# A two-layer transformer kernel: six expert-tile steps moved from the token choice to the sums and norms

## The edit

The tables of `(1, 0)` are made at the end of that group's routing, as for all other groups, and the first three gathers are issued at the start of the next stage. Step -1 (the transpose of the first tile) comes at its start, and steps 0 to 4 are placed at the sums and norms. The rounds 1 to 4 hold no steps any more; round 5 and the place `1pv` hold one fewer. GpSimd and ScalarE no longer take part in the sums of the first two chunks of that group: VectorE does all four tiles of each.

```diff
+def rows_by_pool(l, g, c):
+    return 0 if (l, g) == (0, 1) and c < 2 else BY_POOL
...
     (1, 0): {
-        "round1": 1, "round2": 1, "round3": 1, "round4": 1, "round5": 2, "gates0": 1, "gates1": 1, "0max": 1, "0pT": 1, "0pv": 1,
-        "1max": 1, "1exp": 1, "1pT": 1, "1pv": 2, "routing0": 2, "routing1": 1, "routing2": 1, "routing3": 2, "routing4": 1,
+        "start": 1, "sum1": 1, "sum2": 1, "sum3": 1, "ln0": 1, "ln1": 1, "round5": 1, "gates0": 1, "gates1": 1, "0max": 1, "0pT": 1,
+        "0pv": 1, "1max": 1, "1exp": 1, "1pT": 1, "1pv": 1, "routing0": 2, "routing1": 1, "routing2": 1, "routing3": 2, "routing4": 1,
...
 GpSimd, combine(of), and ScalarE, weigh(l, g, of):
+                    if rows_by_pool(l, g, c) == 0:
+                        continue
...
 GpSimd, layer1_attention(g, tiles):
+                if g == 1:
+                    first_tiles(1, 0)
                 tiles("start")
...
                 deviation(0, GT // 2, GT, LN_EPS)
-                if g == 1:
-                    first_tiles(1, 0)
                 tiles("ln1")
...
 VectorE, routing(l, g, k):
-                elif k == (10, 16)[l] and (l, g) != (1, 0):
+                elif k == (10, 16)[l]:
                     tables(l, g, b + 3)
...
 VectorE, layer1_attention(g, tiles):
-                combine(0, g, (0,))
+                combine(0, g, (0,), rows_by_pool(0, g, 0))
                 tiles("sum0")
-                combine(0, g, (1,))
+                combine(0, g, (1,), rows_by_pool(0, g, 1))
...
                 variance(0, half, GT)
-                if g == 1:
-                    tables(1, 0, 3)
                 tiles("ln1")
```

## The program it belongs to

```
x = x + attention0(layernorm(x))          # 4 x 1024 tokens of 128, rotary, full softmax
x = x + experts0(layernorm(x))            # top 2 of 8 experts (352 wide) + one shared expert
x = x + attention1(layernorm(x))          # gates * (compressed 256 blocks, 64 chosen tokens, windows of 32),
                                          # then its own norm
x = x + experts1(layernorm(x))            # top 2 of 8 experts (512 wide), jittered softmax weights
```

## Where the time went without the edit

| what | us |
| --- | --- |
| median of three runs (955.02 to 966.97) | 964.6 |
| the profiled execution | 965.51 |
| its span | 963.7 |
| TensorE busy | 790.0 |
| VectorE busy | 595.9 |
| GpSimd busy | 411.7 |
| ScalarE busy | 299.0 |

### One profiled run, no edit

The page is one execution under the profiler, slowest core; times in us unless marked ns, Lnnn a source line. Parts: engine busy times, 40 slices in busy tenths (PEclk is TensorE's granted clock), DMA queues, the critical chain, the costliest instruction groups (busy, mean ns, idle before and its releaser), DMA issues.

```text
span 963.7 us, 17670 instructions
## 1 busy us (share of the span) xinstructions
PE 790.0 (82%) x5680; PEld 694.5 (72%) x5681; DVE 595.9 (62%) x1637; ACT 299.0 (31%) x725; POOL 411.7 (43%) x407
## 2 busy tenths in 40 slices
PE   5999977998998789678778676398898798699990
PEld 2676745775888789576778675378888788699990
DVE  5456658754654866476855758868468667554343
ACT  2324431232443233134333331333234333121211
POOL 2111120104426463366535662445337556366652
PEclk9999989999999899899999997598999999799996
DMA  8000012002326354742224454313246565788754
GB/s 288 1 1 1 1 44 61 12 19 62 104 64 184 104 163 104 239 120 66 75 67 124 124 139 142 84 55 113 83 123 185 172 192 164 247 237 247 227 167 136
DMA packets 89821, 114.20 MB, mean 119 GB/s; under 512 B 10896, under 2 KB 64016, under 8 KB 89360
## 3 DMA queue, kind: packets, MB, share of 16 engines
q1 hardware_dynamic: 79760, 92.75, 32.0%
q0 software_dynamic: 9984, 20.47, 7.9%
HBM read 96.66 MB, written 16.52 MB: 117 GB/s over the span
## 4 chain that ended last, share of the span: by engine, by line
PE 55%; DVE 23%; DMA 7%; ACT 5%; issue 5%; POOL 4%; SPq 1%; DVEq 0%; POOLq 0%; ACTq 0%
PE PS L792 16%; PE PS L784 7%; PE PS L883 5%; PE PS L907 5%; PE PS L896 3%; PE PS L854 3%; PE PS L920 3%; DVE act_g L1448 3%; DMA home<-tile_y,home_at 2%; DMA tile_x<-rows,token_at 2%; DVE stats L1463 2%; PE PS L955 2%; DMA normedT<-home 2%; DVE X L1777 2%; POOL rstd L664 1%
## 5 line engine op out<-in xcount | busy, mean ns | idle before, releaser
L792 PE MATMUL PS<-tile_xT,weights_mem 128*128 128x128 f32 x2184 | 299.8, 285 | 43.1 <-DVE act_g L1448 33.2
L792 PEld LDWEIGHTS PS<-tile_xT,weights_mem 128*128 128x128 f32 x2184 | 280.0, 200 | 53.9 <-issue 45.4
L653 POOL DMA_INDIRECT home<-tile_y,home_at x156 | 160.9, 1031 | 253.8 <-ACT tile_y L1193 194.0
L633 POOL DMA_INDIRECT tile_x<-rows,token_at x156 | 157.5, 1009 | 126.0 <-DVE home_at L1622 58.5
L784 PE MATMUL PS<-expert_mem,hidT 128*128 x1092 | 154.4, 283 | 3.4 <-DVE hidT L1451 1.9
L784 PEld LDWEIGHTS PS<-expert_mem,hidT 128*128 128x128 f32 x1092 | 139.4, 198 | 5.7 <-issue 5.3
L1448 DVE SCALAR_TENSOR_TENSOR act_g<-act_g,PS 128x384 f32<-128x384 f32 (+1 forms) x117 | 69.5, 594 | 83.9 <-ACT act_g L1206 83.4
L1206 ACT ACTIVATE act_g<-PS 128x384 f32<-128x384 f32 (+1 forms) x117 | 61.4, 525 | 142.4 <-PE PS L792 141.8
L1451 DVE SCALAR_TENSOR_TENSOR hidT<-act_g,PS 128x384 f32<-128x384 f32 (+1 forms) x117 | 70.0, 598 | 10.8 <-PE PS L792 6.9
L1193 ACT ACTIVATE tile_y<-PS 128x128 f32<-128x128 f32 x117 | 32.5, 278 | 118.5 <-PE PS L784 118.5
L883 PE MATMUL PS<-attention_mem 128*128 128x512 f32 x128 | 64.5, 631 | 4.8 <-ACT attention_mem L1193 4.8
(11 more groups left out here) (240 smaller groups left out, 1100.1 us busy)
## 6 DMA issues: line engine op xcount, KB each, us to landing
weights_mem<-in_wg SPq DMA_DIRECT2D x78, 256.0 KB
weights_mem<-in_wu SPq DMA_DIRECT2D x78, 256.0 KB
weights_mem<-in_wg SPq DMA_DIRECT2D x78, 176.0 KB
weights_mem<-in_wu SPq DMA_DIRECT2D x78, 176.0 KB
rows<-routed SPq DMA_DIRECT2D x4, 1024.0 KB, 6.0
normedT<-home SPq DMA_DIRECT2D x16, 256.0 KB, 4.5
routed<-home SPq DMA_DIRECT2D x16, 256.0 KB, 5.4
tile_x<-rows,token_at POOLq DMA_INDIRECT x156
```

Source lines behind the costliest of these rows:

```text
L633: pool.indirect_dma_start(tile_x[:, t % X_BUFS, :], None, rows[l][g], bass.IndirectOffsetOnAxis(ap=token_at[:, n % 2, t:t + 1], axis=0)).t ...
L653: pool.indirect_dma_start(home[l][g], bass.IndirectOffsetOnAxis(ap=home_at[:, n % 2, t:t + 1], axis=0), tile_y[:, t % Y_BUFS, :], None).th ...
L792: mm = nc.tensor.matmul(bank(tile_banks(alone, c % 2)[m], j * P, (j + 1) * P), weights_mem[:, c % W_BUFS, m, j * P:(j + 1) * P], tile_xT[: ...
```

## Measured

Slower: a run takes 0.69% more time than it did.

Over 20 runs the changed kernel takes 969.84 us at the median (962.88 to 974.1), beside 962.64 us of 20 runs of the kernel before: a ratio of 1.0069, with a 95% interval of 1.0049 to 1.0089. By this ratio the change makes the kernel about 6.6 us slower; the two medians lie 7.2 us apart. The execution profiled after has a span of 966.9 us.

A forecast was written before the change was run, and what follows sets the result against it. No single engine was taken to set the end, but a chain through several, mostly VectorE's. About 12.5 us gained behind nearly cancelled 10 to 12 us more in front, giving 963 us, range 951 to 973.

The forecast's parts named there:

- The gain behind: Token choice and end of attention: five tile steps fewer save some 9.5 us, one step fewer another 3, about 12.5 together.
- The five tiles in front: Sums and norms: five tile steps put 7 us on VectorE's chain, two passes of 0.69 us each, besides new waits.
- the list of new waits in front: Sums and norms: first gather must land before first tile, VectorE awaits half-clock products at each step; 3 to 5 us.
- the tables: Start of the stage: moving ahead of the first load gives back about the 1.5 us that VectorE's extra sums cost.
- the extra sums: First two chunks: VectorE's two extra sums in each, twice, cost 1.5 us at 0.37 us each.
- The strongest way to the other side: Front stage: TensorE at half clock, three products take 6 us a tile, not 3; second-half norms wait; kernel takes 975 us.

## Afterwards

### Why the prediction was wrong

The forecast was "practically no change" at 963 us. The kernel became slower by 0.69%, to 969.84 us, and the interval of 0.49 to 0.89% leaves no change out, though the time lies inside the forecast's range of 951 to 973. The forecast set 10 to 12 us more in front, at the sums and norms, against a gain of about 12.5 us behind them. In the traces the front grew by 17.4 us (the gate logits, VectorE's operation that ends the stage, come 47.7 us behind the issue of the stage's first load instead of 30.3), and the gain behind was 13.5.

**The main cause is a collision of VectorE and GpSimd that the change brought about.** With the first three gathers gone from their old place, GpSimd's sum of norms and output bias (4.51 us) starts right behind the norms, beside VectorE's routing weights. One VectorE operation on two SBUF tensors then takes 5.3 us instead of 0.29, and the gate logits, for which TensorE's products are ready at 645.2 us, come at 649.2. Side by side on one chip the changed kernel took 969.44 us, the same with GpSimd's sum moved out of the way 965.0, and with VectorE's weights moved instead 964.64: 4.4 to 4.8 us of a loss of about 6.5. In an earlier comparison moving the sum was worth less, 967.99 beside 969.84 us. The gate logits came 3.4 to 4.5 us earlier in the three traces that keep the moved steps and lack the collision.

The Trainium skill, in "SBUF — State Buffer", section "SBUF: two separate sides", says that VectorE and GpSimd share a port pair as an exclusive lock: a VectorE operation with two SBUF inputs and a GpSimd operation that reads SBUF exclude each other, and the later one waits out the earlier. The trace agrees that one of the two bears it all: GpSimd's sum took 4.51 us with the collision and 4.54 before the change, so it lost nothing, and VectorE's operation took 5.0 us more. It doesn't show the order, as VectorE's operation is recorded from 641.96 us and the sum from 642.61. VectorE operations with one input (a reciprocal of 0.35 us before, the maxima of the token choice at 1.22 us) ran beside the same sum at their usual times.

Point by point:

- **The gain behind, forecast at 12.5 us from six steps fewer in the token choice and at the end of attention: right.** From the gate logits to the end of attention the trace went from 94.2 to 80.7 us, 13.5 less: 10.7 up to the first maxima of the attention scores (9.5 forecast) and 2.8 behind them (3 forecast).
- **The five tiles in front, forecast as 7 us of VectorE's work and 3 to 5 us of new waits: about right in sum, and partly by luck.** Without the collision the logits came 43.2 to 44.0 us behind the load's issue, where they had come at 30.3: 12.9 to 13.7 us, against 10 to 12 forecast. With the first two tiles alone in front they came at 35.7. The waits were under-sized: with GpSimd's sum moved, VectorE's waits between the first sum and the logits add up to 12.3 us, where they had been 5.5. The two largest in the changed kernel were 3.4 us for the first tile's gate and 6.1 us for the third, whose products stood behind TensorE's gate products.
- **The step that failed is the list of new waits in front.** It held the first gather and TensorE's products, and so only what VectorE waits for through signals. It left out what GpSimd would do once it was free of three gathers: a VectorE operation held for 5.0 us, which delays the logits by 3.4 to 4.5 us and which no semaphore shows. Its size for the other waits was too small as well, 3 to 5 us against 6.8.
- **Also missed: the tables were not free, and the extra sums nearly were.** The tables that say which token goes to which slot were to go ahead of the first load and give back the 1.5 us that VectorE's extra sums would cost. In fact VectorE was still making them until the first sum began, 5.7 us behind the load's issue, where it had begun 4.0 us behind it before. The first sums, 16 operations, took 4.53 us, where 12 had taken 4.35: 0.2 us more. Nor did moving the tables give back 1.5 us: in the kernel before, VectorE made them from 620.30 us on, largely while GpSimd worked on the norms' deviations that VectorE needs next (620.47 to 622.46).
- **The strongest way to the other side, that TensorE stays at half clock in front and the norms of the second half wait for its products, came about in part.** From 625 to 630 us, behind a gap of 4.8 us in TensorE's work, the granted clock was 0.50, the lower of its two levels; sixteen gate products took 3.75 us there, beside 2.05 us for the next sixteen, and VectorE's wait of 6.1 us, ahead of the second half's statistics, lies behind them. From 630.5 us on a tile's three products took 2.8 us from start to start, not the 6 of that case.

**What stays open.** Without the collision the ratio is still 1.002 to 1.005, or 2 to 5 us. With the old plan of steps and only tables, gathers and sums changed (and the sum with the bias moved away) it is 1.0037, so the moved steps are not needed for this remainder. No run changed the tables or the sums alone. The first sums start 1.2 to 2.0 us later in every trace of a changed kernel; with the old plan the end of attention is still 1.4 us late, with the moved steps and no collision it is 0.4 to 1.0 us early. The traces don't show where the remainder arises: the execution of the kernel before that was profiled took 965.51 us, 2.9 above the median of 20 runs, and from the end of attention on its trace has 239.1 us, those without the collision 236.5 to 239.7.

### What to carry to other kernels

When work is taken out of an engine's queue, ask what moves up behind it, and what runs on the neighbour at that new moment: here three gathers had been the accident that kept a GpSimd sum and VectorE's two-input operations apart. An operation that takes many times its usual duration, with no idle time in front of it, can be such a collision; look for it in the view of a single line, where the largest duration stands beside the median. Moving either party took it away here, and the end of attention then came 3.8 to 4.9 us earlier.

### What was not expected of the hardware

The stall on VectorE was also paid in TensorE's clock. Below are windows of 5 us and TensorE's transposes behind the gate logits, first of the changed kernel and then of the kernel with GpSimd's sum moved (in a window: TensorE's products, its weight loads, VectorE, ScalarE, GpSimd, and then the granted clock):

```profile
645.00:650.00 5.00, 0.84 (x6) 0.40 (x6) 4.18 (x9) 0.00 (x0) 2.12 (x1) 0.76 0.00 0
650.00:655.00 5.00, 5.00 (x15) 3.37 (x14) 2.61 (x4) 1.13 (x2) 0.00 (x0) 0.56 0.01 3
649.38 1.87 PE L1164 MATMUL PS<-con_sb,of_token 128*2 128x128 f32 x8 [4.16 <-DVE of_token L1933]
```

```profile
645.00:650.00 5.00, 5.00 (x18) 2.58 (x17) 4.73 (x6) 2.00 (x5) 0.00 (x0) 1.00 0.00 0
650.00:655.00 5.00, 5.00 (x29) 3.68 (x28) 4.86 (x7) 3.04 (x8) 2.71 (x2) 1.00 0.00 0
643.05 1.03 PE L1170 MATMUL PS<-con_sb,of_token 128*2 128x128 f32 x8 [0.32 <-DVE of_token L1939]
```

TensorE stood idle for 4.16 us behind the blocked logits, the granted clock of the window after it was 0.56, and the transposes took 1.87 us instead of 1.03, so that the token choice began 3.2 us behind the logits instead of 2.4.

The recorded start of the GpSimd sum seems not to be the moment at which it blocks: it is 642.61 us, and the VectorE operation that it held would have ended at about 642.3 (from 641.75, two of 0.29). The changed kernel's second trace has the same order, with the sum from 640.35 us and the operations from 639.49. The start of a GpSimd operation in a profile may also just be rough; no run here tells the two apart.
